# Moving the down adapter's splits and low-rank products, and copying the small layers' low-rank rows on chip

## What was changed

The split of the down adapter's columns moves on ScalarE from before piece 10 to behind piece 11, and on VectorE from before piece 10 to behind the last product. `down_low(0)` and `down_low(1)` move behind the first down pair and the last transposes. The adapter product of the second gate and up chunk moves ahead of piece 6. The rows of the second factors of layers 1, 2 and 3 are loaded as one block of 32; VectorE copies the second block (for layer 2 the second and third). The bias of layer 3 comes by a load of its own of two rows, with one ScalarE copy and one VectorE subtraction.

```diff
 ROWS_OF:  "l1_b": ROWS -> BLOCK,  "l3_b": L3_ROWS -> BLOCK    (and l2_b: [ROWS, HID] -> [BLOCK, HID])

 # SyncE
             for n in range(15):
                 piece(n)
+                if n == 5:
+                    sp.dma_start(l3_b_raw[ROWS:L3_ROWS, :], l3_bias).then_inc(bias_landed, 16)

 # ScalarE
             unit_hi(9, None)
-            a_hi("down_a", down_a_cols, down_a_raw[:, 0:(FT - 1) * RANK], RANK)
             unit_hi(10, None)
             silu(1)
             act_hi_part(1, CHUNK_TILES[1])
+            act.wait_ge(bias_landed, 16)
+            copy(l3_b_rows[ROWS:L3_ROWS, :], l3_b_raw[ROWS:L3_ROWS, :]).then_inc(bias_hi, 1)
             unit_hi(11, None)
+            a_hi("down_a", down_a_cols, down_a_raw[:, 0:(FT - 1) * RANK], RANK)
             silu(2)
...
-            b_hi_rows(gathered["l1_b"], l1_b_rows[:, :], l1_b_raw[:, :])
+            b_hi_rows(gathered["l1_b"], l1_b_rows[0:BLOCK, :], l1_b_raw[:, :])
...
 # VectorE
+            def b_copy(landed, dst, raw):
+                dve.wait_ge(landed, 16)
+                nc.vector.tensor_copy(dst, raw).then_inc(b_copied, 1)
...
             unit_lo(9, None)
-            a_lo("down", down_a_cols, down_a_raw[:, 0:(FT - 1) * RANK], RANK)
             unit_lo(10, None)
             product(1)
             act_lo_part(1, CHUNK_TILES[1])
             unit_lo(11, None)
             product(2)
+            a_lo("down", down_a_cols, down_a_raw[:, 0:(FT - 1) * RANK], RANK)
+            dve.wait_ge(bias_hi, 1)
+            lo(l3_b_rows[ROWS:ROWS + 1, :], l3_b_raw[ROWS:ROWS + 1, :],
+               l3_b_rows[ROWS:ROWS + 1, :]).then_inc(bias_ready, 1)
             unit_lo(12, None)
...
             unit_lo(14, None)
+            b_copy(gathered["l1_b"], l1_b_rows[BLOCK:2 * BLOCK, :], l1_b_raw[:, :])
             dve.wait_ge(b_hi, B_N["l1"])
...
+            for block in (1, 2):
+                b_copy(l2_b_landed, l2_b_rows[block * BLOCK:(block + 1) * BLOCK, :], l2_b_raw[:, :])
             dve.wait_ge(b_hi, B_N["l2"])
...
             unit_lo(19, 1)
+            b_copy(gathered["l3_b"], l3_b_rows[BLOCK:2 * BLOCK, :], l3_b_raw[0:BLOCK, :])
             dve.wait_ge(b_hi, B_N["l3"])
...
 # TensorE
             gate_up_lora(0)
+            gate_up_lora(1, last=False)
             pe.wait_ge(x_lo, X_N["x"])
...
-            gu_split(8, 1)
-            gate_up_lora(1)
+            gu_split(8, 1).then_inc(gate_up_done, 1)
             gu_split(9, 0)
             gu_split(9, 1)
-            down_low(0)
             gu_split(10, 0)
             act_transpose(1)
             gu_split(10, 1)
             gate_up_lora(2)
-            down_low(1)
             down_pair(11)
             act_transpose(2)
+            down_low(0)
+            down_low(1)
             down_pair(12)
             down_low(2)
```

More of the change, by code:

```diff
@@ L70 @@
 ROWS, L3_ROWS = 3 * BLOCK, 3 * BLOCK + 2
-ROWS_OF = {"gu_a": P, "gu_b": BLOCK, "down_a": P, "down_b": BLOCK, "l1_a": P, "l1_b": ROWS, "l2_a": P, "l3_a": P,
-           "l3_b": L3_ROWS}
+ROWS_OF = {"gu_a": P, "gu_b": BLOCK, "down_a": P, "down_b": BLOCK, "l1_a": P, "l1_b": BLOCK, "l2_a": P, "l3_a": P,
+           "l3_b": BLOCK}
 G = len(GATHERS)
@@ L92, in lora_chain_program @@
     l3_w = dram("l3_w", [KT // 2, P, 2 * HID])
-    l2_b = dram("l2_b", [ROWS, HID])
+    l2_b = dram("l2_b", [BLOCK, HID])
+    l3_bias = dram("l3_bias", [2, HID])
     tables = {
@@ L102, in lora_chain_program @@
         "l3_a": dram("l3_a", [N_L3 * P, KT * RANK]),
-        "l3_b": dram("l3_b", [N_L3 * RANK + 1, HID]),
+        "l3_b": dram("l3_b", [N_L3 * RANK, HID]),
     }
@@ L147, in lora_chain_program @@
         gu_b_rows = sb("gu_b_rows", [ROWS, FFN], F32R)
-        l1_b_raw = sb("l1_b_raw", [ROWS, HID])
+        l1_b_raw = sb("l1_b_raw", [BLOCK, HID])
         l1_b_rows = sb("l1_b_rows", [ROWS, HID], F32R)
-        l2_b_raw = sb("l2_b_raw", [ROWS, HID])
+        l2_b_raw = sb("l2_b_raw", [BLOCK, HID])
         l2_b_rows = sb("l2_b_rows", [P, HID], F32R)
@@ L207, in lora_chain_program @@
         l2_b_landed = sem("l2_b_landed")
+        bias_landed = sem("bias_landed")
+        bias_hi = sem("bias_hi")
+        bias_ready = sem("bias_ready")
         gathered = {n: sem(f"{n}_gathered") for n in GATHERS}
@@ L251, in lora_chain_program @@
         B_N = {"gu0": 1, "gu1": 2, "gu2": 3, "l1": 4, "l2": 5, "l3": 6}
+        B_COPIED_N = {"gu0": 1, "gu1": 2, "gu2": 3, "l1": 4, "l2": 6, "l3": 7}
         LOW_N = {"gu": 1, "down": 2, "l1": 3, "l2": 4, "l3": 5}
@@ L310, in _ @@
             gather("l3_a", l3_a_raw[:, :])
-            gather("l3_b", l3_b_raw[:, :])
+            gather("l3_b", l3_b_raw[0:BLOCK, :])
         @block.scalar
@@ L403, in _ @@
                 x_hi_half(X1_T[h], 2 * h)
-            b_hi_rows(l2_b_landed, l2_b_rows[0:ROWS, :], l2_b_raw[:, :])
+            b_hi_rows(l2_b_landed, l2_b_rows[0:BLOCK, :], l2_b_raw[:, :])
             act.wait_ge(low_done, LOW_N["l2"])
@@ L419, in _ @@
             x_hi_half(X3_T[1], 2)
-            b_hi_rows(gathered["l3_b"], l3_b_rows[:, :], l3_b_raw[:, :])
+            b_hi_rows(gathered["l3_b"], l3_b_rows[0:BLOCK, :], l3_b_raw[0:BLOCK, :])
             act.wait_ge(low_done, LOW_N["l3"])
@@ L512, in _ @@
             unit_lo(14, None)
+            b_copy(gathered["l1_b"], l1_b_rows[BLOCK:2 * BLOCK, :], l1_b_raw[:, :])
             dve.wait_ge(b_hi, B_N["l1"])
-            lo(l1_b_rows[2 * BLOCK:ROWS, :], l1_b_raw[0:BLOCK, :], l1_b_rows[0:BLOCK, :]).then_inc(b_ready, 1)
+            lo(l1_b_rows[2 * BLOCK:ROWS, :], l1_b_raw[:, :], l1_b_rows[0:BLOCK, :]).then_inc(b_ready, 1)
             unit_lo(15, 0)
@@ L526, in _ @@
                 x_lo_half(X_N["x1"][h], X1_T[h], 2 * h)
+            for block in (1, 2):
+                b_copy(l2_b_landed, l2_b_rows[block * BLOCK:(block + 1) * BLOCK, :], l2_b_raw[:, :])
             dve.wait_ge(b_hi, B_N["l2"])
-            lo(l2_b_rows[ROWS:P, :], l2_b_raw[0:BLOCK, :], l2_b_rows[0:BLOCK, :]).then_inc(b_ready, 1)
+            lo(l2_b_rows[ROWS:P, :], l2_b_raw[:, :], l2_b_rows[0:BLOCK, :]).then_inc(b_ready, 1)
             dve.wait_ge(t_hi, T_HI_N["l2"] - 1)
@@ L540, in _ @@
             unit_lo(19, 1)
+            b_copy(gathered["l3_b"], l3_b_rows[BLOCK:2 * BLOCK, :], l3_b_raw[0:BLOCK, :])
             dve.wait_ge(b_hi, B_N["l3"])
-            lo(l3_b_rows[2 * BLOCK:ROWS + 1, :], l3_b_raw[2 * BLOCK:ROWS + 1, :],
-               l3_b_rows[2 * BLOCK:ROWS + 1, :]).then_inc(b_ready, 1)
+            lo(l3_b_rows[2 * BLOCK:ROWS, :], l3_b_raw[0:BLOCK, :], l3_b_rows[0:BLOCK, :]).then_inc(b_ready, 1)
             dve.wait_ge(t_hi, T_HI_N["l3"] - 1)
@@ L589, in gu_split, with gate_up_lora @@
                         for dst, col in ((gate_bank(c), at), (up_bank(c), at + width)):
-                            mm(dst, x_hl[:, x_part, tile(k)], w_hl[:, w_part, col:col + width],
-                               start=(k == 0 and w_part == 0 and x_part == 0))
-            def gate_up_lora(c):
+                            last = mm(dst, x_hl[:, x_part, tile(k)], w_hl[:, w_part, col:col + width],
+                                      start=(k == 0 and w_part == 0 and x_part == 0))
+                return last
+            def gate_up_lora(c, last=True):
                 pe.wait_ge(t_ready, T_N["up"])
-                pe.wait_ge(b_copied, c + 1)
+                pe.wait_ge(b_copied, B_COPIED_N[f"gu{c}"])
                 pe.wait_ge(b_ready, B_N[f"gu{c}"])
                 mm(gate_bank(c), t_gu[0][:, :], gu_b_chunk(gu_b_rows, slice(0, ROWS), c))
-                mm(up_bank(c), t_gu[1][:, :], gu_b_chunk(gu_b_rows, slice(0, ROWS), c)).then_inc(gate_up_done, 1)
+                up = mm(up_bank(c), t_gu[1][:, :], gu_b_chunk(gu_b_rows, slice(0, ROWS), c))
+                if last:
+                    up.then_inc(gate_up_done, 1)
             def act_transpose(c):
@@ L724, in _ @@
             keep_warm(6)
+            pe.wait_ge(b_copied, B_COPIED_N["l1"])
             pe.wait_ge(b_ready, B_N["l1"])
@@ L767, in _ @@
             l2_square(0, 0, 0, 1)
+            pe.wait_ge(b_copied, B_COPIED_N["l2"])
             pe.wait_ge(b_ready, B_N["l2"])
@@ L797, in _ @@
             pe.wait_ge(ones_ready, 1)
+            pe.wait_ge(bias_ready, 1)
+            pe.wait_ge(b_copied, B_COPIED_N["l3"])
             pe.wait_ge(b_ready, B_N["l3"])
@@ L814, in index_tables @@
     scale |= {"gu_b": zero + 2 * RANK, "down_b": zero + RANK, "l1_b": np.where(padded, 0, RANK),
-              "l3_b": np.where(p >= ROWS, 0, RANK)}
-    base |= {"gu_b": p % BLOCK, "down_b": rank, "l1_b": np.where(padded, N_L1 * RANK, rank),
-             "l3_b": np.where(p >= ROWS, N_L3 * RANK, rank)}
+              "l3_b": zero + RANK}
+    base |= {"gu_b": p % BLOCK, "down_b": rank, "l1_b": np.where(padded, N_L1 * RANK, rank), "l3_b": rank}
     return (np.stack([scale[n] for n in GATHERS], 1).astype(np.int32),
@@ L834, in cols_table, with b_table @@
         return t.reshape(n, r, f // P, P).transpose(0, 3, 2, 1)
-    def b_table(t, extra):
```

(12 more changed lines are left out.)

## The computation

```python
# 128 tokens, width 512, FFN width 1376; every layer picks the adapter of its batch item
def lora_add(base, inp, A, B):                       # layer 0, rank 16
    return base + (inp @ A.T) @ B.T * 0.5
gate = lora_add(x @ W_gate.T, x, A_gate, B_gate)
up   = lora_add(x @ W_up.T,   x, A_up,   B_up)
act  = silu(gate) * up
x = x + lora_add(act @ W_down.T, act, A_down, B_down)
x = x + (x @ B1.T) @ A1.T                            # layer 1, rank 16, low-rank only
x = x + x @ W2.T + (x @ A2) @ B2.T * 0.5             # layer 2, rank 32
x = x + x @ W3.T + bias + (x @ A3.T) @ B3.T          # layer 3, rank 16
```

## Where the time went without the edit

| | before |
|---|---|
| time, median of 3 runs | 61.72 us |
| the profiled execution: its time | 61.09 us |
| its span on the slowest core (core 3) | 59.3 us |
| spans of the eight cores | 58.3, 58.6, 58.7, 59.3, 58.2, 58.3, 58.6, 58.9 us |
| busy on core 3: TensorE, VectorE, ScalarE | 85%, 57%, 49% |
| DMA moved | 12.31 MB |
| granted TensorE clock | 1.000 on six cores, 0.992 and 0.993 on two |

### Profiler output for the unedited kernel

One profiled execution on the slowest core, in us unless ns is written; L12 is line 12 of the kernel. 1 busy time (PEld: TensorE's weight loads), 2 busy tenths in 40 slices (PEclk: granted clock), 3 DMA queues, 4 the chain that ended last, 5 costly groups with the idle time before them and its releaser, 6 DMA issues.

```text
span 59.3 us, 810 instructions; the slowest of 8 cores (58.2 to 59.3 us)
## 1 busy us (share of the span) xinstructions
PE 50.5 (85%) x299; PEld 39.1 (66%) x299; DVE 33.5 (57%) x57; ACT 29.3 (49%) x55; POOL 11.0 (19%) x15
## 2 busy tenths in 40 slices
PE   1999999999986999953859799999989899899820
PEld 1993852463424788733737799898969799689710
DVE  3020040024999996902772895979963794798610
ACT  2700400006759847008507929699248569945320
POOL 4007500000005888888100000000000000000000
PEclk9999999999999999999999999999999999999999
DMA  0796989999999999999999999995000000000022
GB/s 0 183 344 159 293 265 321 286 264 363 346 347 327 319 352 303 328 336 328 330 277 283 301 278 281 283 379 224 11 0 11 6 0 0 6 0 0 0 75 102
DMA packets 3940, 12.31 MB, mean 208 GB/s; under 512 B 680, under 2 KB 952, under 8 KB 3936
## 3 DMA queue, kind: packets, MB, share of 16 engines
q1 hardware_dynamic: 3392, 11.27, 60.9%
q0 software_dynamic: 400, 0.97, 6.2%
q10 hardware_dynamic: 144, 0.01, 0.2%
HBM read 12.00 MB, written 0.26 MB: 207 GB/s over the span
## 4 chain that ended last, share of the span: by engine, by line
DMA 38%; DVE 19%; PE 18%; ACT 9%; issue 6%; SPq 5%; ACTq 0%
DMA w_raw<-gu 24%; PE banks L552 15%; DMA down_a_raw<-down_a,index 14%; DVE w_hl L431 11%; SPq L271 5%; ACT w_hl L316 4%; DVE l_b_rows L431 2%; PE banks L648 2%; PE banks L606 2%; DVE act_hl L431 1%; DVE act_nat L458 1%; ACT act_hl L316 1%; DVE t_l L431 1%; DVE x_hl L431 1%; ACT x_hl L316 1%
## 5 line engine op out<-in xcount | busy, mean ns | idle before, releaser
L431 DVE TENSOR_TENSOR w_hl<-w_raw,w_hl 128x512 fp32r<-128x512 f32 (+2 forms) x19 | 18.4, 985 | 4.5 <-ACT w_hl L316 3.4
L552 PE MATMUL banks<-w_hl,x_hl 128*128 128x256 f32 (+2 forms) x90 | 17.1, 326 | 1.0 <-ACT w_hl L316 0.7
L316 ACT ACTIVATE w_hl<-w_raw 128x512 fp32r<-128x512 f32 (+2 forms) x19 | 16.0, 858 | 1.2 <-DMA w_raw<-gu 1.1
L552 PEld LDWEIGHTS banks<-w_hl,x_hl 128*128 128x128 f32 x90 | 13.3, 189 | 2.9 <-issue 1.9
L552 PE MATMUL banks<-w_raw 128*128 128x512 f32 x20 | 10.5, 656 | 0.1
L552 PE MATMUL banks<-w_hl,act_hl 128*128 128x256 f32 x60 | 8.6, 293 | 0.0
L552 PE MATMUL banks<-warm 128*128 128x256 f32 x32 | 7.3, 374 | 1.2 <-DVE warm L476 1.2
L552 PEld LDWEIGHTS banks<-w_hl,act_hl 128*128 128x128 f32 x60 | 7.6, 190 | 0.5 <-DVE w_hl L431 0.2
L552 PEld LDWEIGHTS banks<-warm 128*128 128x128 f32 x32 | 5.7, 251 | 2.2 <-DVE warm L476 1.2
L552 PEld LDWEIGHTS banks<-w_raw 128*128 128x128 f32 x20 | 3.5, 202 | 3.6 <-issue 1.9
L290 POOL DMA_INDIRECT down_a_raw<-down_a,index x1 | 1.7, 1691 | 11.5 <-DMA w_raw<-gu 11.5
(11 more groups left out here) (68 smaller groups left out, 53.6 us busy)
## 6 DMA issues: line engine op xcount, KB each, us to landing
w_raw<-gu SPq DMA_DIRECT2D x7, 512.0 KB, 12.7
w_raw<-down_pairs SPq DMA_DIRECT2D x5, 512.0 KB, 17.1
w_raw<-l_w SPq DMA_DIRECT2D x4, 512.0 KB, 16.5
w_raw<-gu SPq DMA_DIRECT2D x2, 704.0 KB, 15.8
w_raw<-piece SPq DMA_DIRECT2D x1, 448.0 KB, 5.4
w_raw<-piece SPq DMA_DIRECT2D x1, 320.0 KB, 3.0
out<-out_nat SPq DMA_DIRECT2D x2, 128.0 KB, 1.8
w_raw<-down_tail SPq DMA_DIRECT2D x1, 192.0 KB, 16.5
```

The lines of the kernel that those rows point to most:

```text
L316: return nc.scalar.activation(dst, src, ACT.Copy)
L431: return nc.vector.tensor_tensor(dst, src, hi.bitcast(F32), ALU.subtract)
L552: return nc.tensor.matmul(dst, stationary, moving, start=start, stop=True, skip_group_check=True)
```

## Forecast, written ahead of the run

Bound by a chain of splits through ScalarE, VectorE and TensorE. Core 3 stays about level (59.3), core 4 reaches 58.2 + 0.9 + 0.9 = 60.0, the slowest goes from 59.3 to about 60.2; forecast 62.4 us, range 61.4 to 63.2.

## Measured

The kernel now needs 2.8% more time.

| | before | after |
|---|---|---|
| time, median of 4 runs each | 61.61 us (60.83 to 61.78) | 63.13 us (62.84 to 63.15) |
| ratio of after to before, 95% interval | | 1.028, 1.014 to 1.041 |
| the profiled execution: its time | 61.09 us | 63.14 us |
| its span on the slowest core | 59.3 us (core 3) | 61.3 us (core 4) |
| DMA moved on that core | 12.31 MB | 11.92 MB |

What follows compares the result with a forecast made beforehand.

Steps and rivals of the forecast that it cites:

- ScalarE's wait for the gathered down adapter: Before the late gate and up splits: its removal starts core 3's first down pair nearly 3 us sooner, core 4 gains 0.4.
- The 0.3 us set aside on core 4 for the queues: Gate and up stage, core 4: deducted, with about 0.5 for the bias copy, from 1.2 us gained, leaving 0.4.
- Two groups of low-rank products: Ahead of the second down pair: 0.64 and 0.65 us, formerly hidden, now exposed; 1.3 us later, 0.9 net on core 4.
- The bias copy on ScalarE: Gate and up stage, core 4: a new ScalarE step that takes back about 0.5 us of the 1.2 gained.
- Row copies: VectorE's on-chip copies, 0.42 us each: plus 0.4 in layer 1's splits, 0.1 in layer 2, 0.4 before layer 3's products.
- Cores like core 4: Whole span: 58.2 + 0.9 + 0.9 = 60.0 us, up to 60.5 where the pieces land later.
- The slowest core ends at 60.2 us: Whole span: the slowest core goes from 59.3 to about 60.2 us, while core 3 stays about level at 59.3.

## Looking back

### Why the direction was right and the size was half

The change lost 1.5 us (61.61 to 63.13), and the main cause is where it puts the two steps on layer 3's bias row, in the densest stretch of splits. With the whole change in place and only these steps and their load moved to the start of the kernel, the time was 61.56 us: 1.6 us of the loss, or 1.1 against the kernel before as it ran beside each (loss 1.5 there, 0.4 here). These steps cost in two ways. ScalarE's copy delays the split of piece 11 by 0.77 us, and that lengthens TensorE's idle stretch ahead of the first down pair from 0.67 to 1.44 us, with which falls of TensorE's granted clock (a core's mean clock under 0.98 over its span) went from 0 of 32 cores, in four executions of eight, to 7 of 32. The second cause are the copies of adapter rows on VectorE: the way from the down low-rank result to the end grew from 21.8 to 22.75 us in the mean of the cores, 0.95 us, on all of them alike, and stayed so with the bias steps early. The change has two halves. The moves of the down splits and products, alone, made the kernel faster by 1.2 us (60.09 against 61.33); the on-chip rows and the bias steps, alone, made it slower by 2.7 (64.05), and by 1.2 with the bias steps early (62.36 against 61.17).

Point by point:

- **ScalarE's wait for the gathered down adapter leaves the chain, worth nearly 3 us on core 3 and 0.4 on core 4 by the end of the gate and up stage.** Right in direction: the first down pair started 2.1 us sooner on core 3 and 0.6 on core 4. Part of the wait came back as one for piece 10 itself, 1.28 us on core 3 and 1.07 on core 4. The 0.3 us set aside on core 4 for the queues show in no row: the split of piece 10 started 1.07 us sooner where 1.2 was expected.
- **Two groups of low-rank products, hidden before, now stand behind the first down pair and make the down result 1.3 us later.** Right behind the pair: 4.00 us from the first down pair to the down result before, 5.36 with the moves alone. But they were not wholly hidden before: the pair then started 1.46 us behind ScalarE's split of piece 11 and now 1.11 behind it, so 0.35 us come back ahead of the pair and the net price is 1.0. In the whole change these products and VectorE's bias subtraction (0.69 us) cover each other: with the products moved into the idle stretch, the way still took 5.01 us, as TensorE waited for the split behind the subtraction. Without the products behind the pair the subtraction shows in full, which is why the rows and bias steps alone cost as much as 2.7 us.
- **The bias copy on ScalarE costs about 0.5 us.** Mis-sized: it took 0.77 us of ScalarE's line, start to start, for two rows of 512 (busy 0.63). VectorE's subtraction had no term of its own; that this did no harm to the sum is luck, as the products behind the pair cover it.
- **Row copies 0.4, 0.1 and 0.4 us, for layers 1, 2 and 3.** Right: 0.45, 0.08 and 0.44 us by core 0's timelines of the whole change and of the moves alone, and 0.95 in the mean of the cores, for 0.9.
- **Cores like core 4 end at 60.0 us.** Right for the cores that keep their clock: 59.2 to 60.0, though with two wrong terms that nearly cancel, 0.27 too little for the bias copy and 0.35 not counted in front of the pair.
- **The slowest core ends at 60.2 us. This is the step that failed.** The forecast had no term for TensorE's clock. The change joins TensorE's idle time ahead of the first down pair into one stretch of 1.44 us. On the two slowest cores of the profiled execution the granted clock fell behind it from full to half speed, to 0.50 from 34 to 36 us on core 4, and at least one core of every execution had a fall. From the first down pair to the down result such a core takes 6.90 us instead of 5.36, 1.5 us more, and as the time is that of the slowest core, one core is enough. The slowest span was 61.3 us, the slowest with its clock kept 60.0.

The Trainium skill, in "TensorE: Matmul & The Clock Gate", section "What's actually happening", says of this clock that "activity releases the throttle" and has two levels in its table, half and full. The trace shows both, 0.50 and 1.00. With 12 products on zeros in the idle stretch, the executions with a fall went from four of four to one of four.

What stays open:

- How the loss from the bias steps divides into ScalarE's 0.77 us and the clock. In the profiled execution the slowest core with a fall ends 1.3 us behind the slowest without; filling the idle stretch, with all else in place, gained 0.6 (62.52 us).
- Why some cores keep their clock behind the same idle stretch. A stretch ahead of the first down pair is also not the only place: with the low-rank products in the stretch one core had 0.50 from 12 to 14 us, and the kernel before had falls in 6 of 20 executions.
- The whole change with early bias steps (61.56) lies 1.5 us above the moves alone (60.09), and the row copies explain 0.95 of it. In the mean over all cores and executions the distance is only 1.1 us (58.96 and 57.85 us of span), which the copies nearly explain; the rest lies in how far the slowest core is behind the others, and no run tells that apart.

### What to carry to other kernels

A step's price is its place: two rows of bias cost as much as a full tile (0.63 us on ScalarE for 2x512, 0.60 for 128x512), and they belong where both engines wait anyway, not between the splits that feed TensorE. If TensorE's idle time is gathered into one stretch, count on a half-speed stretch behind it on some of the cores (1.5 us here), and put there the small products that have to run somewhere. When delays lie beside each other, undo them one at a time and both ways round: taking the low-rank products away from behind the first down pair shortened the way to the down result by only 0.35 of the 1.36 us that they had added, as the bias subtraction then came to light. And try the halves of a change alone: here one gained 1.2 us and the other lost 2.7.

### What the runs showed of the hardware

- The number of rows hardly counts on ScalarE and VectorE. Rounding 2x512 took ScalarE 0.63 us, 32x512 0.61 and 98x512 0.62; the subtraction took VectorE 0.69 us for 1x512 and 0.69 for 128x512. So loading 32 rows instead of 96 saved ScalarE nothing and added 0.42 us copies to VectorE. The Trainium skill, in "VectorE: DVE Perf Modes", section "Why `tensor_reduce` can't reduce along partition axis", describes each partition's lane as a pipeline of its own; VectorE's rows agree.
- 0.39 MB less DMA (12.31 to 11.92 MB) shows in no wait: neither ScalarE nor TensorE waited for a transfer behind piece 10 on any core of the changed kernel's profile.
- With the clock at 0.50 the same 16 low-rank products took 2.05 us instead of 1.21.
